# Layer 1 of a two-layer graph network: where VectorE loads the four base columns of a body

## What was changed

The four columns of a body were loaded together by one instruction just ahead of the first add, in tick 6. Now each is loaded by an instruction of its own, in ticks 2, 3, 4 and 5, after the gates' addition of that tick and before its messages are multiplied, and is kept in a register until its add. The load ahead of the adds of the last body, after the loop, stays as it was.

```diff
-            bases = []
+            bases = [None] * QUAD
...
                         dve.tensor_tensor(gates, z, gates, ALU.add).then_inc(pre_ready, 1)
+                    for four in range(QUAD if windows == 1 and not (static(i) and i == QUADS) else 0):
+                        if (at := quad_at(k, i, 3 + four)) and at[1] == QUAD:
+                            bases[four] = base_of(QUAD * at[0] + four)
                     if at := chunk_at(k, i, 2):
                         weigh_messages(*at)
...
                         if at := quad_at(k, i, 7):
                             if at[1] == QUAD and not (static(i) and i == QUADS):
-                                bases[:] = bases_of(*at)
                                 for four in range(2):
                                     add(at[0], four, bases[four], QUAD * at[0] + four)
```

## The program it belongs to

```python
ei = jnp.concatenate([x[src], edge_attr], axis=-1)
core = jnp.maximum(ei @ W1 + b1, 0.0) @ W2 + b2
gate = jax.nn.sigmoid(ei @ Wg + bg)
msg = gate * core
agg = jax.ops.segment_sum(msg, dst, num_segments=x.shape[0])
out = agg + x
```

## Baseline

| what | value |
|---|---|
| time, median of 3 | 1736.89 us (1735.86 to 1737.77) |
| the profiled execution, its span | 1734.69 us, 1732.9 us |
| PE, DVE, ACT, POOL busy, share of the span | 91%, 72%, 43%, 70% |
| stretch 889.70 to 1721.00 us (layer 1), length | 831.30 us |
| PE busy in it | 822.23 us |
| DVE busy in it | 722.80 us |
| ACT busy in it | 634.02 us |
| granted TensorE clock in it | 1.00 |
| chain of waits from 890 to 1675 us: issue, largest line | 12.7%, PE L1013 10.1% |

### One profiled run, no edit

How to read it: one execution, slowest core, us unless ns; L and a number is a source line. 1 busy time by engine, 2 the same in 40 slices (tenths; PEclk the granted TensorE clock), 3 DMA queues, 4 the chain that set the end, 5 groups by cost and what they waited for, 6 DMA issues and landing times.

```text
span 1732.9 us, 39514 instructions
## 1 busy us (share of the span) xinstructions
PE 1582.1 (91%) x12020; PEld 1408.8 (81%) x12020; DVE 1240.7 (72%) x2528; ACT 748.8 (43%) x1283; POOL 1213.7 (70%) x1257
## 2 busy tenths in 40 slices
PE   5798799789979988897999999999999999999996
PEld 4676677677767776775999999999999999999996
DVE  6465456546645555653888888888898888888886
ACT  3000000000000000002777776777878787878784
POOL 7777777777777777774776767767666766666661
PEclk9899799879979898998999999999999999999998
DMA  6665666566656656665888888888888888888771
GB/s 199 179 197 168 177 189 204 143 181 207 187 156 199 188 158 186 194 199 170 274 268 252 267 253 266 256 268 253 260 256 261 255 260 249 259 248 257 247 230 46
DMA packets 201219, 375.45 MB, mean 217 GB/s; under 512 B 71937, under 2 KB 91982, under 8 KB 201138
## 3 DMA queue, kind: packets, MB, share of 16 engines
q0 software_dynamic: 80000, 245.84, 46.9%
q1 hardware_dynamic: 104232, 112.86, 20.9%
q10 hardware_dynamic: 16906, 15.82, 3.3%
HBM read 324.82 MB, written 49.56 MB: 216 GB/s over the span
## 4 chain that ended last, share of the span: by engine, by line
PE 37%; POOL 28%; issue 16%; DVE 11%; ACT 3%; DMA 3%; DVEq 2%; POOLq 0%; SPq 0%; ACTq 0%
POOL x_rows L522 27%; PE bank L1013 6%; PE bank L1015 5%; PE bank L1014 5%; PE bank L981 5%; PE bank L999 5%; PE bank L850 3%; DVE msg L1397 3%; DMA x_rows<-in_x,src_slot 2%; PE bank L941 2%; DVE rows L1412 2%; DVE h_lo L1419 2%; DVE edge_r L1309 2%; PE bank L988 1%; PE bank L987 1%
## 5 line engine op out<-in xcount | busy, mean ns | idle before, releaser
L538 POOL DMA_INDIRECT rows<-node_table,src_slot x625 | 618.1, 989 | 289.0 <-issue 167.7
L522 POOL DMA_INDIRECT x_rows<-in_x,src_slot x625 | 592.7, 948 | 193.7 <-issue 187.4
L850 PE MATMUL bank<-whot,x_rows 128*128 128x128 f32 x2500 | 362.8, 309 | 97.2 <-DMA x_rows<-in_x,src_slot 74.8
L850 PEld LDWEIGHTS bank<-whot,x_rows 128*128 128x128 f32 x2500 | 342.6, 221 | 133.2 <-issue 102.4
L1013 PE MATMUL bank<-w_hi,h_hi 128*128 128x256 f32 x1250 | 349.0, 279 | 6.2 <-ACT bank L715 6.2
L1015 PE MATMUL bank<-w_hi,h_lo 128*128 128x256 f32 x1250 | 347.8, 278 | 0.0
L1014 PE MATMUL bank<-w_lo,h_hi 128*128 128x256 f32 x1250 | 347.0, 278 | 0.0
L1013 PEld LDWEIGHTS bank<-w_hi,h_hi 128*128 128x128 f32 x1250 | 235.0, 188 | 9.2 <-issue 8.6
L702 ACT ACTIVATE h_hi<-bank 128x512 fp32r<-128x512 f32 x313 | 185.4, 592 | 120.7 <-PE bank L999 118.6
L1419 DVE SCALAR_TENSOR_TENSOR h_lo<-bank,h_hi 128x512 fp32r<-128x512 f32 x313 | 214.4, 685 | 32.0 <-ACT h_hi L702 30.9
L1014 PEld LDWEIGHTS bank<-w_lo,h_hi 128*128 128x128 f32 x1250 | 235.3, 188 | 0.0
(11 more groups left out here) (115 smaller groups left out, 2184.2 us busy)
## 6 DMA issues: line engine op xcount, KB each, us to landing
edge_gates<-z_s SPq DMA_DIRECT2D x150, 256.0 KB
z_s<-edge_gates SPq DMA_DIRECT2D x150, 256.0 KB
edge_f<-in_edge_T SPq DMA_DIRECT2D x125, 160.0 KB
x_rows<-in_x,src_slot POOLq DMA_INDIRECT x625, 3.2
rows<-node_table,src_slot POOLq DMA_INDIRECT x625, 4.1
e_f<-in_edge_spilled_T SPq DMA_DIRECT2D x150, 64.0 KB
node_table<-table_s ACTq DMA_DIRECT2D x20, 224.0 KB
src_slot<-in_src SPq DMA_DIRECT2D x250, 2.5 KB
```

The costliest lines, as they stand in the source:

```text
L522: pool.indirect_dma_start(out=x_rows[:, q * GROUP + j, :], out_offset=None, in_=x, in_offset=bass.IndirectOffsetOnAxis(ap=src_slot[:, q, j ...
L538: pool.indirect_dma_start(out=rows[:, at, :], out_offset=None, in_=h_table, in_offset=bass.IndirectOffsetOnAxis(ap=src_slot[:, four, j:j + ...
L850: last = pe.matmul(bank[5 + slot][:, c * NB * WIN:(c + 1) * NB * WIN], x_rows[:, q * GROUP + j, c * P:(c + 1) * P], whot[:, slot, j, :, :] ...
```

## Timing with the edit

The kernel now needs 0.62% less time.

The changed kernel takes 1725.73 us (median of 4, 1724.36 to 1726.84) against 1736.51 us of the kernel before, measured beside it: 10.8 us less, a ratio of 0.9938 with a 95% interval of 0.9926 to 0.995.

What follows compares the result with a forecast made beforehand. TensorE was taken as the bound, busy 822.23 of 831.30 us; removing VectorE's stop gives 31 x 0.33 = 10 us, of which part may return as waits, leaving 8 to 9 us: 1728 us, range 1720 to 1738 us.

Steps and rivals of the forecast that it cites:

- TensorE sets the pace, and VectorE has little to spare: Stretch where the change acts: TensorE busy 822.23 of 831.30 us, VectorE following at 722.80 us.
- The stop of about 1.0 us a body goes: VectorE ahead of the first add: waits while its sequencer fetches four columns, about 31 us over 31 bodies; the change removes it.
- TensorE loses 0.33 us a body, 10 us in all, at the first edge product behind the stop: Edge product after late `h_lo`: starts 0.69 us after the turning of rows, undisturbed 0.36 us; 31 x 0.33 = 10 us.
- A single load costs about 0.5 us of the sequencer: VectorE's sequencer, each of four places: load about 0.31 us plus register work about 0.18 us.
- About 0.1 us of each single load stays exposed: Four places behind the gates' addition: its 0.69 us covers most of each load; VectorE gains 0.6 to 1.0 us a body.
- One to two microseconds come back as waits for ScalarE or the gathers: ScalarE and gathers, near their own limits: part of the 10 us returns as waits, leaving 8 to 9 us likeliest gain.
- The way to the slower side, each single load exposed at 0.5 us: Sequencer does not run ahead: 2.0 us a body against 1.0, 15 us more, 1752 us; slower by over 0.2%: chance 0.08.

Runs made afterwards that it cites:

- the first experiments: Changed kernel with one load of four in tick 2 (1723.19 us) or tick 5 (1725.56 us), four single loads before the add (1775.46 us), or no load (1724.48 us).

## Review

### Why the prediction was right: the stop reached TensorE for a third to a half of its length

The prediction was 1728 us (1720 to 1738), faster; 1725.73 us was measured, 10.8 us less than the 1736.51 us beside it. The path that it named, from the stop over the late low half to TensorE, is the right one; that its size came out near 10 us is in part luck, as the point on TensorE's loss below shows.

In what follows a body is 20 tiles of edges, worked through in ten ticks; the low half is VectorE's operation on `h_lo`, which TensorE waits for; the add is the first addition into `sumT1`, in tick 6. Early bodies are the first 11, up to about 1170 us; the later ones also normalise nodes.

The main cause of the measured outcome: before, the load of four columns stood directly behind the low half, which waits for ScalarE. At that place the sequencer of VectorE has nothing handed on beyond the low half itself, so only 0.6 us was covered of about 1.5 us of fetching and register work and up to 0.2 us until the add began, and VectorE stood still for 1.10 us in an early body. TensorE saw 0.39 us of that (28.22 us a body before, 27.83 us after) and 0.45 us in the later bodies, where the stop was 0.90 to 1.0 us; from the first add to the last that makes 11.7 us. The change moved the loads behind the gates' addition, where they start before that addition does. With the loads taken out of the bodies altogether the time from the first add to the last was 847.4 us, exactly that of the changed kernel, so what the change removed is all that the loads had cost. With one load of four moved two operations earlier in its own tick, and nothing split, the kernel took 1725.11 us against 1737.87 us beside it. Splitting the load contributed nothing: with one load of four in tick 2 it took 1723.19 us.

Point by point:

- TensorE sets the pace, and VectorE has little to spare: right. With a stop of 0, 1.10 and 2.38 us ahead of the add an early body lasted 27.83, 28.22 and 29.57 us. The first 1.10 us cost 0.39 us; the next 1.28 us cost 1.35 us. So about 0.7 us of a stop at this place is free, and VectorE's wait for TensorE's sums gained about as much: 1.75 to 1.97 us in an early body before, 2.69 us after. It holds for this place alone: a stop of 0.98 us two ticks earlier was wholly free in the early bodies.
- The stop of about 1.0 us a body goes: right, all of it, in the 30 bodies whose load was moved; the load of the last body stayed as it was.
- TensorE loses 0.33 us a body, 10 us in all, at the first edge product behind the stop: right in mechanism, wrong in where the time is lost, and near in size by luck. The row that I read, 0.69 us from the turning of rows to the edge product at 1204.53 us, is the longest behind any add; at the same place of the other 29 bodies it is 0.35 to 0.51 us, mostly 0.43 us, against 0.36 us undisturbed. That place gives 0.07 us a body, about 2 us in 30 bodies. The larger part is at the third turning behind the add, 0.50 to 0.64 us against 0.36 us, where TensorE again waits for a low half. In the body read closely the two make 0.30 us, and slower starts of the products in between the rest of 0.39 us.
- A single load costs about 0.5 us of the sequencer: too small. Four in a row started 0.7 us apart, because each has two pieces of register work, an assertion and gaps of its own.
- About 0.1 us of each single load stays exposed: wrong, without harm. None was, because the sequencer was not level with the engine there but about a microsecond ahead. One load in the changed kernel starts at 1050.0 us, and the addition that it stands behind starts on the engine at 1051.21 us.
- One to two microseconds come back as waits for ScalarE or the gathers: not seen. TensorE waits 4.9 us for ScalarE between 900 and 1675 us where it was 5.8 us, and for the gathers not at all; the likeliest time was 2 us too high.
- The way to the slower side, each single load exposed at 0.5 us: it did not happen at the four places of the change. The same four loads put directly ahead of the first add did it, worse than I had priced it: 1775.46 us against 1737.97 us, since of the stop beyond 1.10 us not half but all reached TensorE.

What the first experiments had assumed also fell: a load does not need an idle engine to hide in. Where a load of four stands decides, and the arithmetic is the same in early bodies of four traces: about 1.5 us of work and up to 0.2 us until the next operation starts, counted from about the start of the last low half, against the engine work handed on in between. Behind the low half, ahead of the add: 0.60 us covered, 1.10 us stop. Behind the low half of tick 4: 0.73 us covered, 0.98 us stop. Behind the gates' addition of tick 6: 1.43 us covered, 0.15 us late. Behind that of tick 5: 2.18 us covered, no stop. With 0.15 us late the kernel took 1725.11 us, with the load in tick 4 1731.03 us, with none late (tick 5) 1725.56 us. Being a tick ahead of the use is neither needed (the third) nor enough (the second).

The Trainium skill, page "Perfetto Trace Analysis", section "DVE / Act Engine Instruction", has the sequencer push an instruction into a wait queue and be ready for the next one at once. Where the instructions ahead wait for nothing the trace agrees: a load starts 1.2 to 1.3 us before the instruction that stands ahead of it. Behind a low half that waits for ScalarE it does not, and the measurement decides: in the kernel before, between 900 and 1675 us, the low half waits 65 times for ScalarE, and in none of these waits does the sequencer begin a piece of work; its next piece begins 13 to 18 ns after the low half does. Why this wait holds the sequencer no run here shows.

A stop of nearly the same length in tick 4 (0.98 us) was free in the early bodies and cost as much as before in the later ones. The later bodies leave VectorE less to spare: in the changed kernel its wait for TensorE's sums is 2.69 us in an early body and about 0.8 us in a later one, and with the load in tick 4 about 2.0 and 0.2 to 0.3 us. This goes with the normalising work of VectorE in the later bodies. That it is the reason is argued from these waits; no run took that work out.

### What to carry to other kernels

In these runs a register load on a busy engine is priced by where it stands in the program, not by how early it is: put it behind operations whose waits are long met, with at least as much engine time handed on since the last operation that really waits as the load and its register work take, and not right behind one that waits. Loading several registers at once is cheaper than singly (1.5 against 2.8 us for four), so splitting could pay only where one long load can't be covered, and no run here had such a place. And where TensorE looks busy all the time, read its lost time from the distances of its starts: 0.39 us a body here, 11.7 us in all, with almost nothing in the idle column.

### What the runs showed of the hardware that was not expected

VectorE's sequencer runs well ahead of the engine: a load began 1.3 us before the addition ahead of it, with two operations handed on and not begun. It did not pass an operation that was waiting: in none of 65 waits of the low half for ScalarE did it begin any work. One instruction that fetches four registers takes 0.35 us, nearly the 0.30 us of one that fetches a single register; most of the cost is the register work behind it, one piece of 0.18 us for each value and gaps between.
